# Local attention: the values' product in two column tiles, sines of k added on GpSimd, the norm bound on VectorE, three buffers for three tiles

## What was changed

- `weigh`: each head's product is two matmuls, of query columns 0 to 63 and 64 to 127, each with the same 65 moving columns, written to output partitions 0 to 63 and 64 to 127.
- `add_sines` of q and k in one VectorE operation (128x1024) is now `add_sines_q` on VectorE (128x512) and `add_sines_k` on GpSimd (128x512, after the power).
- The bound of the squared norm (`max` with 1e-24, 128x16) is now `clamp` on VectorE, after `cosines`.
- `copy_y` on GpSimd (128x128) is gone: TensorE transposes `y_all` itself.
- `t1` is used in both of its buffers and `ssc` has two; `hr` and `vl` have three buffers in place of two. `prob` and `qkT` now lie in the memory of `qT` and `kT` of the cross attention.

```diff
+    VB = 3
-        hr = sb("hr", [128, 2, 2, 128], f32r)
+        hr = sb("hr", [128, VB, 2, 128], f32r)
-        ssc = sb("ssc", [128, 2 * HL])
+        ssc = sb("ssc", [128, 2, 2 * HL])
+        prob = qT[:, :, :, :].rearrange("p (b q) n t -> p b (q n) t", b=2)
+        qkT = kT[:, :, :, :].rearrange("p (b q) n t -> p b (q n t)", b=2)
-        vl = sb("vl", [128, 2, HL, DL + 1])
+        vl = sb("vl", [128, VB, HL, DL + 1])
...
# TensorE
-                    eng.wait_ge(l_yb.sem, after(l_yb, g))
+                    eng.wait_ge(y_in.sem, after(y_in, g))
-                    eng.transpose(ps[:, LB_HT, 0:128], yb[:, s % 2, :], ident[:, :]).then_inc(l_ht.sem, 1)
+                    eng.transpose(ps[:, LB_HT, 0:128], y_all[:, s, :], ident[:, :]).then_inc(l_ht.sem, 1)
...
                     for i in range(CH):
-                        mm = eng.matmul(ps[:, LB_P[c], i * (DL + 1):(i + 1) * (DL + 1)],
-                                        probT[:, c * CH + i, :], vl[:, s % 2, 2 * i + c, :], start=True, stop=True)
+                        for w in (slice(0, 64), slice(64, 128)):
+                            mm = eng.matmul(ps[w, LB_P[c], i * (DL + 1):(i + 1) * (DL + 1)],
+                                            probT[:, c * CH + i, w], vl[:, s % VB, 2 * i + c, :], start=True, stop=True)
...
# VectorE
                 def cosines():
-                    eng.wait_ge(l_rot.sem, after(l_rot, g - 1))
-                    eng.tensor_tensor(t1[:, 0, :, :]...
+                    eng.wait_ge(l_rot.sem, after(l_rot, g - 2))
+                    eng.tensor_tensor(t1[:, b, :, :]...
+                def clamp():
+                    eng.wait_ge(l_ss.sem, after(l_ss, g))
+                    eng.wait_ge(l_rn.sem, after(l_rn, g - 2))
+                    eng.tensor_scalar(ssc[:, b, :], ss[:, b, :], 1e-24, None, ALU.max).then_inc(l_ssc.sem, 1)
-                    eng.tensor_tensor(flat, flat, t2[:, b, :, :].rearrange("p a b -> p (a b)"), ALU.add)\
-                       .then_inc(l_add.sem, 1)
+                    eng.tensor_tensor(t1[:, b, 0, :], t1[:, b, 0, :], t2[:, b, 0, :], ALU.add).then_inc(l_addq.sem, 1)
                 def unit_norm():
-                    eng.wait_ge(l_add.sem, after(l_add, g))
+                    eng.wait_ge(l_addq.sem, after(l_addq, g))
+                    eng.wait_ge(l_addk.sem, after(l_addk, g))
                 if active(L_ROT):
                     squares()
                     cosines()
+                    clamp()
                 if active(L_PROJ):
                     split_tokens()
                 if active(L_ROT):
-                    add_sines()
+                    add_sines_q()
...
# GpSimd
-                    eng.tensor_copy(yb[:, b, :], y_all[:, s, :]).then_inc(l_yb.sem, 1)
-                    eng.tensor_scalar(ssc[:, :], ss[:, b, :], 1e-24, 1.0, ALU.max, ALU.mult).then_inc(l_ssc.sem, 1)
-                    eng.tensor_tensor(rn[:, b, :], ssc[:, :], nhalf[:, :], ALU.pow).then_inc(l_rn.sem, 1)
-
-                if active(L_PROJ):
-                    copy_y()
+                    eng.tensor_tensor(rn[:, b, :], ssc[:, b, :], nhalf[:, :], ALU.pow).then_inc(l_rn.sem, 1)
+                def add_sines_k():
+                    eng.wait_ge(l_t1.sem, after(l_t1, g))
+                    eng.wait_ge(l_t2.sem, after(l_t2, g))
+                    eng.tensor_tensor(t1[:, b, 1, :], t1[:, b, 1, :], t2[:, b, 1, :], ALU.add).then_inc(l_addk.sem, 1)
                 if active(L_ROT):
                     rotary()
                     inv_norm()
+                    add_sines_k()
```

More of the change, by code:

```diff
@@ L152, in build @@
         rot = sb("rot", [128, 2, 2 * INNER])
-        qkT = sb("qkT", [128, 2, 2 * INNER])
         qT = sb("qT", [128, QKB, SLABS, 128])
         kT = sb("kT", [128, QKB, SLABS, 128])
+        prob = qT[:, :, :, :].rearrange("p (b q) n t -> p b (q n) t", b=2)
+        qkT = kT[:, :, :, :].rearrange("p (b q) n t -> p b (q n t)", b=2)
         kraw = sb("kraw", [128, 2, SLABS, 128])
@@ L164, in build @@
         vblock = vx[:, :, :, :].rearrange("p b c (i w) -> p b c i w", w=ROWS + DX)
-        vl = sb("vl", [128, 2, HL, DL + 1])
+        vl = sb("vl", [128, VB, HL, DL + 1])
         top = sb("top", [128, 2, HX])
-        prob = sb("prob", [128, 2, HL, 128])
         probX = sb("probX", [128, 2, HX, 128])
@@ L173, in build @@
         oT = sb("oT", [128, INNER])
-        yb = sb("yb", [128, 2, D])
         ybf = sb("ybf", [128, RING, D])
@@ L199, in build @@
         y_in = signal("y_in")
-        l_yb, l_ht, l_htc = signal("l_yb"), signal("l_ht"), signal("l_htc", 2)
+        l_ht, l_htc = signal("l_ht"), signal("l_htc", 2)
         l_hh, l_hi, l_hr = signal("l_hh"), signal("l_hi"), signal("l_hr")
@@ L204, in build @@
         l_raw, l_sq, l_v, l_ss, l_ssc, l_rn = (signal(n) for n in ("l_raw", "l_sq", "l_v", "l_ss", "l_ssc", "l_rn"))
-        l_t2, l_t1, l_add, l_rot = signal("l_t2", 2), signal("l_t1"), signal("l_add"), signal("l_rot")
+        l_t2, l_t1, l_rot = signal("l_t2", 2), signal("l_t1"), signal("l_rot")
+        l_addq, l_addk = signal("l_addq"), signal("l_addk")
         l_qkt, l_qktc = signal("l_qkt"), signal("l_qktc")
@@ L506, in project_qk @@
                     for c in range(2):
-                        mm = project(ps[:, LB_QK + c, :], s % 2, c)
+                        mm = project(ps[:, LB_QK + c, :], s % VB, c)
                     mm.then_inc(l_qk.sem, 1)
@@ L521, in project_v @@
                             eng.wait_ge(y_in.sem, after(y_in, g + NS - 1))
-                    project(ps[:, LB_V, :], s % 2, 2).then_inc(l_vp.sem, 1)
+                    project(ps[:, LB_V, :], s % VB, 2).then_inc(l_vp.sem, 1)
                 def qk_T():
@@ L784, in high_part @@
                     s = t - L_PROJ
-                    g, b = layer * NS + s, s % 2
+                    g, b = layer * NS + s, s % VB
                     eng.wait_ge(l_hh.sem, after(l_hh, g))
-                    eng.wait_ge(l_vp.sem, after(l_vp, g - 2))
+                    eng.wait_ge(l_vp.sem, after(l_vp, g - VB))
                     eng.activation(hr[:, b, 0, :], hhi[:, :].bitcast(fp32), ACT.Copy).then_inc(l_hi.sem, 1)
@@ L807, in value @@
                     s = t - L_ROT
-                    g, b = layer * NS + s, s % 2
+                    g, b = layer * NS + s, s % VB
                     eng.wait_ge(l_vp.sem, after(l_vp, g))
-                    eng.wait_ge(l_pv.sem, after(l_pv, g - 2))
+                    eng.wait_ge(l_pv.sem, after(l_pv, g - VB))
                     eng.activation(vl[:, b, :, 0:DL], ps[:, LB_V, :].rearrange("p (h d) -> p h d", d=DL), ACT.Copy)\
@@ L901, in _ @@
             begin(eng, x_stat, x_mv, x_ve, x_norm, x_q, x_max, x_rsum, x_o, x_res,
-                  x_stat2, x_mv2, x_ve2, y_in, l_hh, l_hr, l_ss, l_t1, l_add, l_rot, l_max, l_sub, l_rsum, l_o, y_attn,
+                  x_stat2, x_mv2, x_ve2, y_in, l_hh, l_hr, l_ss, l_ssc, l_t1, l_addq, l_rot, l_max, l_sub, l_rsum, l_o, y_attn,
                   f_stat, f_mv, f_ve, f_norm, f_hid)
@@ L1060, in step_l @@
                 active = within(t)
-                flat = t1[:, 0, :, :].rearrange("p a b -> p (a b)")
                 def split_tokens():
@@ L1071, in split_tokens @@
                     eng.wait_ge(l_hh.sem, after(l_hh, g))
-                    eng.wait_ge(l_vp.sem, after(l_vp, g - 2))
-                    eng.tensor_tensor(hr[:, b, 1, :], hTl[:, b, :], hhi[:, :].bitcast(fp32), ALU.subtract)\
+                    eng.wait_ge(l_vp.sem, after(l_vp, g - VB))
+                    eng.tensor_tensor(hr[:, s % VB, 1, :], hTl[:, b, :], hhi[:, :].bitcast(fp32), ALU.subtract)\
                        .then_inc(l_hr.sem, 1)
@@ L1081, in cosines @@
                     eng.wait_ge(l_raw.sem, after(l_raw, g))
-                    eng.wait_ge(l_rot.sem, after(l_rot, g - 1))
-                    eng.tensor_tensor(t1[:, 0, :, :].rearrange("p a (h d) -> p a h d", d=DL),
+                    eng.wait_ge(l_rot.sem, after(l_rot, g - 2))
+                    eng.tensor_tensor(t1[:, b, :, :].rearrange("p a (h d) -> p a h d", d=DL),
                                       raw[:, b, :, :].rearrange("p a (h d) -> p a h d", d=DL),
@@ L1094, in squares, with add_sines_q @@
                        .then_inc(l_ss.sem, 1)
-                def add_sines():
+                def clamp():
+                    s = t - L_ROT
+                    g, b = layer * NS + s, s % 2
+                    eng.wait_ge(l_ss.sem, after(l_ss, g))
+                    eng.wait_ge(l_rn.sem, after(l_rn, g - 2))
+                    eng.tensor_scalar(ssc[:, b, :], ss[:, b, :], 1e-24, None, ALU.max).then_inc(l_ssc.sem, 1)
+                def add_sines_q():
                     s = t - L_ROT
@@ L1110, in unit_norm @@
                     eng.tensor_tensor(rot[:, b, :].rearrange("p (h d) -> p h d", d=DL),
-                                      flat.rearrange("p (h d) -> p h d", d=DL),
+                                      t1[:, b, :, :].rearrange("p a (h d) -> p (a h) d", d=DL),
```

(18 more changed lines are left out.)

## What the kernel has to compute

```python
qkv = shift_token(x) @ wqkv
q, k, v = jnp.split(qkv, 3, axis=-1)           # to 8 heads of 64
q = t / jnp.clip(jnp.linalg.norm(t), 1e-12) * qs   # the same for k with ksc
q = q * cos * scale + rotate_half(q) * sin * scale
k = k * cos / scale + rotate_half(k) * sin / scale
sim = jnp.where(mask, -max, jnp.einsum('bhwid,bhwjd->bhwij', q * 8.0, k))
out = jnp.einsum('bhwij,bhwjd->bhwid', jax.nn.softmax(sim), v)
x = x + out @ wo
# then the FFN of the layer
```

## Baseline

| what | value |
|---|---|
| time, median of 3 runs | 1080.65 us (1080.19 to 1080.88) |
| the profiled execution's own time | 1079.91 us |
| its span | 1078.1 us |
| TensorE matmuls busy | 982.3 us (91%) |
| VectorE busy | 860.3 us (80%) |
| GpSimd busy | 655.1 us (61%) |
| ScalarE busy | 646.3 us (60%) |
| mean granted TensorE clock | 0.988 of full speed |
| chain that ended last, by engine | PE 85%; issue 6%; DVE 5%; POOL 2% |

### Profiler output for the unedited kernel

The page is one execution under the profiler, slowest core; times in us unless marked ns, Lnnn a source line. Parts: engine busy times, 40 slices in busy tenths (PEclk is TensorE's granted clock), DMA queues, the critical chain, the costliest instruction groups (busy, mean ns, idle before and its releaser), DMA issues.

```text
span 1078.1 us, 30656 instructions
## 1 busy us (share of the span) xinstructions
PE 982.3 (91%) x11244; PEld 892.4 (83%) x11366; DVE 860.3 (80%) x1957; ACT 646.3 (60%) x1291; POOL 655.1 (61%) x744
## 2 busy tenths in 40 slices
PE   4899899999869999999999999789999999999998
PEld 3788888888748888888888899678888888888998
DVE  3576777677489999999999677699999999997665
ACT  2344434444447777777777566567777777775665
POOL 2444444444269777777788233488777788774553
PEclk9999999999989999999999999899999999999999
DMA  7100100000000000000000000000000000000011
GB/s 213 38 3 2 32 8 3 4 3 3 2 2 1 2 2 1 2 1 1 1 2 1 11 2 2 21 1 1 2 2 1 2 2 2 1 2 2 21 30 32
DMA packets 17747, 12.48 MB, mean 12 GB/s; under 512 B 4884, under 2 KB 16064, under 8 KB 17600
## 3 DMA queue, kind: packets, MB, share of 16 engines
q1 hardware_dynamic: 17600, 10.50, 3.5%
HBM read 8.40 MB, written 2.10 MB: 10 GB/s over the span
## 4 chain that ended last, share of the span: by engine, by line
PE 85%; issue 6%; DVE 5%; POOL 2%; ACT 1%; SPq 1%; DMA 0%; DVEq 0%; POOLq 0%; ACTq 0%
PE ps L570 9%; PE ps L654 8%; PE ps L396 6%; PE ps L546 6%; PE ps L445 5%; PE ps L487 5%; PE ps L594 5%; PE ps L559 5%; PE ps L530 5%; PE ps L342 5%; PE ps L489 4%; PE ps L488 4%; PE ps L669 4%; PE ps L351 4%; PE ps L580 3%
## 5 line engine op out<-in xcount | busy, mean ns | idle before, releaser
L1342 POOL TENSOR_TENSOR t<-raw,tab 128x512 f32<-128x512 f32 x128 | 192.6, 1525 | 108.8 <-ACT raw L796 99.2
L1354 POOL TENSOR_TENSOR rn<-ssc,nhalf 128x16 f32<-128x16 f32 x64 | 189.9, 2967 | 5.3
L708 ACT ACTIVATE probX<-ps 128x1024 f32<-128x1024 f32 x64 | 65.5, 1024 | 132.3 <-PE ps L351 132.3
L796 ACT ACTIVATE raw<-ps 128x1024 f32<-128x1024 f32 x64 | 65.5, 1024 | 117.2 <-PE ps L489 117.2
L570 PEld LDWEIGHTS ps<-vl,probX 128*128 128x128 f32 x1024 | 124.5, 193 | 5.5
L487 PE MATMUL ps<-wr,hr 128*128 128x512 f32 x192 | 87.1, 453 | 39.5 <-issue 25.9
L570 PE MATMUL ps<-vl,probX 128*128 128x65 f32 x1024 | 122.5, 273 | 0.0
L1377 POOL TENSOR_TENSOR rstd<-ve,nhalf 128x1 f32<-128x1 f32 x64 | 35.8, 560 | 105.1 <-DVE ve L1194 105.1
L654 PE MATMUL ps<-hTf,w 128*128 128x128 f32 (+1 forms) x768 | 98.6, 278 | 0.0
L351 PE MATMUL ps<-qT,kT 32*128 32x128 f32 x1024 | 92.2, 297 | 0.0
L1214 DVE SCALAR_TENSOR_TENSOR hid<-ps,b,gate 128x128 f32<-128x128 f32 (+1 forms) x192 | 58.7, 343 | 41.9 <-PE ps L654 40.4
(11 more groups left out here) (135 smaller groups left out, 2842.0 us busy)
## 6 DMA issues: line engine op xcount, KB each, us to landing
out_dram<-x_all SPq DMA_DIRECT2D x8, 256.0 KB, 2.3
wqkv<-L_ffn_wqkv_dram SPq DMA_DIRECT2D x2, 768.0 KB, 6.5
w<-L_ffn_w_dram SPq DMA_DIRECT2D x2, 341.0 KB
x_all<-x_dram SPq DMA_DIRECT2D x1, 512.0 KB, 5.7
y_all<-ctx_dram SPq DMA_DIRECT2D x1, 512.0 KB, 7.1
wol<-L_ffn_wo_dram SPq DMA_DIRECT2D x2, 256.0 KB, 4.6
x_all<-x_dram SPq DMA_DIRECT2D x1, 256.0 KB, 3.2
y_all<-ctx_dram SPq DMA_DIRECT2D x1, 256.0 KB, 4.1
```

Source lines behind the costliest of these rows:

```text
L1342: eng.tensor_tensor(w[:, :, :, dst], r[:, :, :, src], bc(tab[:, 1:4:2, dst].unsqueeze(2), [128, 2, HL, H2]), ALU.mult)\
L1354: eng.tensor_tensor(rn[:, b, :], ssc[:, :], nhalf[:, :], ALU.pow).then_inc(l_rn.sem, 1)
```

## Measured

The kernel now needs 4.2% more time.

The changed kernel takes 1124.35 us (median of 4, 1120.46 to 1128.26) against 1080.42 us before in the same comparison: a ratio of 1.0415 with a 95% interval of 1.0394 to 1.0436. It is 44 us slower; the forecast was 1076 us. The profiled execution took 1128.26 us, with a span of 1125.7 us and a granted clock of 0.982 (0.988 before).

A forecast was written before the change was run, and what follows sets the result against it. A VectorE-GpSimd loop was taken to cap local attention: 4.75 + 0.1 + 2.92 + 1.3 + 0.2 = 9.27 us, less perhaps 0.1, so some 9.2 a step; 64 x -0.07 is -4.5 us, about 1076 us, range 1058 to 1095.

The forecast's parts named there:

- the first term of the loop's sum: Local attention step: from the start of the unit norm to the end of the cosines pass 4.75 us.
- the faster product: Values' product on TensorE in local attention: would free perhaps 0.1 us of the loop, where the residual waits for TensorE.
- The rest of the loop: Local attention: clamp about 0.1 us, power 2.92, add of k on GpSimd about 1.3, hand-overs about 0.2.
- The sum: VectorE and GpSimd's loop in one local attention step, all terms: 9.27 us, against 9.28 before.
- -0.07 us a step: Forecast change of each of 64 local attention steps, to some 9.2 us: -4.5 us in all.
- the loop between VectorE and GpSimd: Local attention: this loop, made longer by the change, caps the product's gain, at 9.27 us a step.
- VectorE's halved add: Add of sines in local attention: halving it doesn't help, as the unit norm then waits for GpSimd; no size given.
- the third buffers and the copy left out: Local attention: these parts of the change end no wait in the rows; no size given.
- The product: TensorE's values' product, 1.73 us a step: about 0.9 if column tiles overlap, 1.7 if weight loads queue; about equally likely.
- The strongest way to slower: Local attention: queued loads and doubled instructions cost TensorE 0.2 us a step, or GpSimd's add takes 1.5 us; about 1093 us.

## Afterwards

### Why the prediction was wrong

- **The main cause.** The add of k's sines on GpSimd is what makes the changed kernel slower: with that addition alone put back on VectorE it took 1049.61 us instead of 1124.35. It costs in two ways. It stands in a loop through both engines (unit norm, the rest of VectorE's step up to the cosines, clamp, power 2.90 us, add 1.28 us, unit norm). And it lets GpSimd's next sine product start 0.13 us ahead of the unit norm that waits for the same add, and the two exclude each other: the norm takes 2.23 us. When the sine products were made to start after the unit norm, the norm fell from 2.23 to 1.23 us and the time to 1093.41 us. As ratios to the kernel before, measured beside each, the three are 0.9742, 1.0415 and 1.0148: of the 73 us that the moved add costs, about 29 hang on the order of those two starts, and about 44 remained with the starts ordered. Not all of the 44 is length of the loop: the cosines then ran into a sine product and took 1.63 us in place of 1.21, which over 64 steps is about 27 us (an estimate; no run has the add on GpSimd without any collision).
- **The step that failed: the first term of the loop's sum, 4.75 us from the start of the unit norm to the end of the cosines.** The number was read where the norm started first, at 445.74, with the sine products of the next sequence starting 0.6 us later. It was carried over to a schedule in which the norm's start is tied to the end of a GpSimd operation. After the change the same stretch takes 5.58 us, as the norm starts behind a sine product and takes 2.23 us instead of 1.21; the operations between, which the faster product does free, give back 0.20 us, where 0.1 was forecast. The rest of the loop (clamp, power, add of k, hand-overs) was forecast at 4.52 us and measured 4.40 (power 2.90, add 1.28). The sum was 9.27 us a step, like the 9.28 of the kernel before, and 9.98 was measured: the missing 0.7 us, times 64 steps, is the whole loss. What the sum lacked is a term for two operations on different engines that meet. (The forecast then used -0.07 us a step, where its own terms, 9.27 less 0.1 against 9.28, give -0.11; that is 2.6 us in all and decides nothing.)
- **Right: the loop between VectorE and GpSimd caps the step, and VectorE's halved add doesn't help.** After the change the norm waits 0.86 us a step for GpSimd's add, so what VectorE was spared comes back as idle time. Also right: the third buffers and the copy left out are worth nothing that shows.
- **The product: half luck, and mis-sized.** Whether the column tiles gain anything was held to be even odds. Forecast was 0.9 us if they do; measured 1.08 us against 1.73 before. The 0.9 rested on 34 ns a matmul, from a burst's length in the timeline, set against 108 ns from the chain of waits; in the timeline the product took 1.89 us before and 1.15 after. On the kernel before, the column tiles alone brought 27 us (1050.49 against 1077.41 us). The forecast held that gain for capped in the changed kernel, and it is: TensorE waits 0.98 us a step for the unit norm.
- **The other side.** The strongest way to slower was said to be queueing weight loads or a slower GpSimd add, 1093 us. Neither happened. Shared use of memory by the two engines was not in the list, though the trace before had it. There two sine products took 2.99 us together, the first of them starting during the unit norm (which ran from 445.74 to 446.95 us), while two that were made to start after the norm took 2.50 us:

```profile
446.37 2.99 POOL L1342 TENSOR_TENSOR t<-raw,tab 128x512 f32<-128x512 f32 x2 [1.77 <-ACT raw L796]
```

- **The range.** It went from 1058 to 1095 us; its top allowed for 0.2 us a step more, not for 0.7.

The Trainium skill, "SBUF — State Buffer", section "Who interferes with whom", states that a VectorE instruction with two SBUF inputs contends with a GpSimd instruction that reads SBUF, that the port pair which they share is an exclusive lock, and that the order of issue decides who blocks. The traces agree for the sine products: in the kernel after the first one ends at 468.42 and the norm ends 1.07 us later, at 469.49, although alone it takes 1.21 us. They do not agree for the power while it runs (see below). By that rule, once the order of the two starts is seen, up to one sine product of 1.29 us would have been added to the sum of 9.27 us, 10.56 us at most as an estimate; 9.98 was measured.

The Trainium skill, "TensorEngine Tiling (Array Packing)", section "Theoretical Speedup", gives up to 2 times for a dimension of at most 64. Here two column tiles of 64 brought 1.73 / 1.08 = 1.6 times for the product by itself.

### What to carry to other kernels

Before moving an operation to another engine, write down the loop that it joins, all the way round through both engines, and ask at each of its links what starts beside it: a duration read in a trace holds only for the neighbours that it had there. Here one operation's end freed both the next one on its own engine and one on another engine, and the next on its own won the start, by 0.13 us, in step after step; as the two couldn't run together, the critical one lost each time. A wait that orders them can be worth more than it costs (here 29 us). Make a change of several parts in its parts: here one part alone was worth -27 us and another cost 73.

### What the runs showed of the hardware

- VectorE's multiplications of 128x1024 and GpSimd's of 128x512, each reading two tensors from on-chip memory, ran one after the other where they met, and the wait shows as length of the one that started second, not as idle time. Three cases fit one line. The second operation's end minus its 1.21 us is 468.28, 461.11 and 460.60 us (the unit norm after the change, the cosines where the sine products wait for the norm, the cosines where the add of k is back on VectorE). The GpSimd operation ahead of it ended at 468.42, 461.24 and 460.72 us. So the second behaves as if its work began 0.12 to 0.14 us before the first one's recorded end. It goes both ways: the unhindered GpSimd sine product takes 1.29 us, and 2.26 us behind the unit norm. This tile's rows of the kernel after, 467 to 471 us (durations in ns, least, median, most):

```profile
L1344 POOL TENSOR_TENSOR t<-raw,tab x2: 1287/1775/2263, 467.1 to 468.4; 128x512 f32<-128x512 f32 x2
...
L1118 DVE TENSOR_TENSOR rot<-t,rn x1: 2235/2235/2235, 467.3 to 467.3; 128x1024 f32<-128x1024 f32 x1
```

- Small operations pay the same price. GpSimd's bound of the norm (128x16), in the kernel before, mostly met VectorE's cosines: 1.18 us as a rule, 0.27 at the least. The profile shows the difference as length, not as a wait. The clamp on VectorE that replaced it, which reads one tensor, takes 0.17 us as a rule, but 1.22 us in the kernel after where a sine product ran until 323.65 us (322.45 to 323.67). A VectorE operation with one of its inputs in PSUM, `o_sb` (128x256), kept its length: 403 to 426 ns in all 128 of the kernel after, though two of them run beside a sine product in each usual step (469.62).

```profile
L1351 POOL TENSOR_SCALAR ssc<-ss x64: 273/1177/1232, 298.8 to 977.2; 128x16 f32<-128x16 f32 x64
```

- The power on GpSimd, which also has two inputs (128x16) and lasts 2.9 us, does not hold VectorE up once it runs: in the kernel before, a VectorE add of 128x1024 that started 0.78 us into it (442.21) took 1.22 us, and in the kernel after the add of q started 0.29 us into it and took 0.68 us for half the size. But it can be held up itself: where the same VectorE add had started 0.09 us before it (322.16 and 322.25, kernel before), the power took 3.90 us. Why it takes part in the exclusion only as the second wasn't tried.
- With the product as whole matmuls again and all else as changed, the kernel has two stable patterns of the same loop, 9.25 and 9.96 us a step, one in each layer. In both layers the pattern stands from the fourth step on and holds until the last two; what decides between them was not tried.
- Two stationary tiles of 64 columns, with 65 moving columns in float32, took less than one of 128: 34 ns each (1.08 us for 32), against 108 ns. Whether the two run at the same time or each weight load is only shorter (138 against 193 ns in the mean) wasn't tried.
